# Weight copies moved from VectorE to POOL, and the landing counter moved from POOL to SP

## What was changed

POOL no longer counts landings. After its memsets it runs a loop over all rounds that copies the weights of every slot, with the two waits VectorE had. SP counts the landings: in its issue loop, before it waits for the place of a piece, it forwards the pieces that this wait depends on, and after its last load it forwards the rest. VectorE's loop keeps the cast of slot 2 with its two waits.

```diff
@@ -139,13 +139,25 @@
         def _(sp):
             sp.dma_start(first[:], x_first).then_inc(first_loaded, 16)
             sp.dma_start(short[:], x_short).then_inc(short_loaded, 16)
+
+            def forward(i):
+
+                sp.wait_ge(loaded[i], 16)
+                sp.sem_inc(landed, PIECES[i].n)
+
+            forwarded = 0
             for i, p in enumerate(PIECES):
                 if p.end > RING_CHUNKS:
+                    while PIECES[forwarded].first < p.end - RING_CHUNKS:
+                        forward(forwarded)
+                        forwarded += 1
                     sp.wait_ge(products, ROUND + p.end - RING_CHUNKS)
                 at = p.first % RING_CHUNKS * CHUNK
                 sp.dma_start(ring[:].rearrange("p r c -> p (r c)")[:, at:at + p.n * CHUNK], x_pieces[i]
                              ).then_inc(loaded[i], 16)
             sp.dma_start(last_idx[:], x_last).then_inc(last_loaded, 16)
+            for i in range(forwarded, N_PIECES):
+                forward(i)
 
             for name in ("category", "company", "movie", "decade", "person"):
                 sp.wait_ge(finished[name], 1)
@@ -173,9 +185,14 @@
             nc.gpsimd.memset(column(W_B_COMPANY)[0:B_MOVIE], 1.0).then_inc(masks_set, 1)
             nc.gpsimd.memset(column(W_B_MOVIE)[0:B_MOVIE], 0.0).then_inc(masks_set, 1)
 
-            for i, p in enumerate(PIECES):
-                pool.wait_ge(loaded[i], 16)
-                pool.sem_inc(landed, p.n)
+            pool.wait_ge(masks_set, ROUND + 1 + N_BLOCKS + 6)
+            with pool.Fori(0, N_ROUNDS) as r:
+                for s in range(ROUND):
+                    pool.wait_ge(landed, ROUND * r + s + 1)
+                    pool.wait_ge(products, ROUND * r + s + 1)
+                    nc.gpsimd.tensor_copy(slot_weights[s][:, 0:FACTORS],
+                                          ring[:, r % RING_ROUNDS, s * CHUNK:s * CHUNK + FACTORS].bitcast(F32)
+                                          ).then_inc(weights_set, 1)
 
         @block.scalar
         def _(act):
@@ -222,15 +239,10 @@
 
             def rounds(name):
                 with dve.Fori(ROUNDS_TO[name] - ROUNDS[name], ROUNDS_TO[name]) as r:
-                    for s in range(ROUND):
-                        chunk = ring[:, r % RING_ROUNDS, s * CHUNK:(s + 1) * CHUNK]
-                        dve.wait_ge(landed, ROUND * r + s + 1)
-                        dve.wait_ge(products, ROUND * r + s + 1)
-                        nc.vector.tensor_copy(slot_weights[s][:, 0:FACTORS], chunk[:, 0:FACTORS].bitcast(F32)
-                                              ).then_inc(weights_set, 1)
-                        if s == 2:
-                            nc.vector.tensor_copy(slot_floats[s][:], chunk[:, FACTORS:CHUNK]
-                                                  ).then_inc(converted_by_dve, 1)
+                    dve.wait_ge(landed, ROUND * r + ROUND)
+                    dve.wait_ge(products, ROUND * r + ROUND)
+                    nc.vector.tensor_copy(slot_floats[2][:], ring[:, r % RING_ROUNDS, 2 * CHUNK + FACTORS:3 * CHUNK]
+                                          ).then_inc(converted_by_dve, 1)
 
             def hold(name):
                 dve.wait_ge(products, ROUND * (1 + ROUNDS_TO[name]))
```

## The program it belongs to

```python
B_rows, LF = 512, 64            # N: decade 12, movie 7500, category 32, person 12500, company 2500
decades = norm(d @ W_dec, sum(d, axis=1))
movies = m @ W_mov
decades = norm(decades, sum(m, axis=1))
categories = norm(c @ W_cat, sum(c, axis=1))
persons = norm(p @ W_per, sum(p, axis=1))
companies = norm(q @ W_com, sum(q, axis=1))
return concatenate([decades, movies, categories, persons, companies], axis=1)
```

## The kernel as it stood

| what | before |
|---|---|
| median of 3 runs (range) | 132.19 us (131.95 to 133.16) |
| the profiled execution: time / span | 132.26 us / 130.3 us |
| mean granted TensorE clock | 0.961 of full speed |
| PE / DVE / ACT / POOL busy | 80% / 47% / 53% / 1% |
| hardware DMA queue | 95.5% of 16 engines, 52.70 MB, 404 GB/s |

### Its profile

One profiled execution on the slowest core, in us unless ns is written; L12 is line 12 of the kernel. 1 busy time (PEld: TensorE's weight loads), 2 busy tenths in 40 slices (PEclk: granted clock), 3 DMA queues, 4 the chain that ended last, 5 costly groups with the idle time before them and its releaser, 6 DMA issues.

```text
span 130.3 us, 7668 instructions
## 1 busy us (share of the span) xinstructions
PE 104.3 (80%) x2793; PEld 98.5 (76%) x2793; DVE 61.3 (47%) x257; ACT 69.5 (53%) x118; POOL 1.3 (1%) x23
## 2 busy tenths in 40 slices
PE   1029909993899998993981999799999959999990
PEld 0029809992899997993971999699999949999990
DVE  0010074555456554551556455455555535565542
ACT  3070033773357775773760367577777736676640
POOL 4000000000000000000000000000000000000000
PEclk9999995999689999999998699999999999999999
DMA  4989899898898998989989899999999999999941
GB/s 110 485 373 532 362 441 464 362 532 373 385 520 362 475 430 373 532 362 464 441 373 532 365 419 475 410 407 393 445 453 431 406 414 437 404 420 412 394 170 40
DMA packets 3634, 52.72 MB, mean 404 GB/s; under 512 B 416, under 2 KB 1056, under 8 KB 1840
## 3 DMA queue, kind: packets, MB, share of 16 engines
q1 hardware_dynamic: 3632, 52.70, 95.5%
HBM read 52.04 MB, written 0.66 MB: 404 GB/s over the span
## 4 chain that ended last, share of the span: by engine, by line
PE 51%; DMA 36%; DVE 6%; issue 3%; ACT 1%; DVEq 1%; ACTq 0%; POOLq 0%
PE main_ps L289 45%; DMA ring<-x_piece 31%; DMA first<-x_first 4%; PE b_ps L281 3%; PE a_ps L281 2%; DVE main_ps L221 1%; DVE inverse L209 1%; DVE divisor L208 1%; DVE weights L229 1%; ACT floats L191 0%; ACT short_floats L185 0%; DVE is_zero L207 0%; DVE held_movie L237 0%; DVE held_company L237 0%; DVE floats L232 0%
## 5 line engine op out<-in xcount | busy, mean ns | idle before, releaser
L289 PE MATMUL main_ps<-weights,floats 128*64 128x65 f32 x2736 | 96.2, 231 | 14.2 <-DVE weights L229 9.2
L289 PEld LDWEIGHTS main_ps<-weights,floats 128*64 128x64 f32 x2736 | 91.0, 143 | 19.4 <-ACT floats L191 7.7
L191 ACT CAST floats<-ring 128x512 f32 x114 | 65.5, 616 | 50.8 <-PE main_ps L289 36.1
L229 DVE COPY weights<-ring 128x64 f32 x171 | 33.4, 196 | 47.5 <-PE main_ps L289 30.6
L232 DVE CAST floats<-ring 128x512 f32 x57 | 24.4, 427 | 0.0
L281 PE MATMUL a_ps<-first_weights,first_floats 128*128 128x195 f32 x8 | 2.9, 548 | 7.5 <-ACT short_floats L185 7.5
L281 PEld LDWEIGHTS a_ps<-first_weights,first_floats 128*128 128x128 f32 x8 | 2.5, 330 | 7.8 <-issue 7.8
L221 DVE COPY main_ps<-b_ps 128x260 f32<-128x260 f32 x2 | 0.9, 438 | 9.1 <-PE b_ps L281 9.1
L183 ACT CAST first_floats<-first 128x2048 f32<-128x2048 int32 x1 | 1.9, 1898 | 4.5 <-DMA first<-x_first 4.5
L240 DVE COPY first_weights<-first 128x512 f32<-128x512 f32 x1 | 0.4, 427 | 6.5 <-DMA first<-x_first 6.5
L281 PEld LDWEIGHTS b_ps<-first_weights,first_floats 128*128 128x128 f32 x24 | 3.4, 224 | 0.0
(11 more groups left out here) (33 smaller groups left out, 8.2 us busy)
## 6 DMA issues: line engine op xcount, KB each, us to landing
ring<-x_piece SPq DMA_DIRECT2D x7, 4608.0 KB, 21.5
ring<-x_piece SPq DMA_DIRECT2D x2, 2880.0 KB, 21.0
ring<-x_piece SPq DMA_DIRECT2D x1, 3456.0 KB, 19.5
ring<-x_piece SPq DMA_DIRECT2D x1, 2304.0 KB, 22.1
ring<-x_piece SPq DMA_DIRECT2D x1, 1728.0 KB, 23.0
first<-x_first SPq DMA_DIRECT2D x1, 1280.0 KB, 5.8
ring<-x_piece SPq DMA_DIRECT2D x1, 1152.0 KB, 23.7
ring<-x_piece SPq DMA_DIRECT2D x2, 576.0 KB, 24.7
```

The source lines that it names most:

```text
L191: nc.scalar.copy(slot_floats[s][:], ring[:, r % RING_ROUNDS, s * CHUNK + FACTORS:(s + 1) * CHUNK]).then_inc(converted_by_act, 1)
L229: nc.vector.tensor_copy(slot_weights[s][:, 0:FACTORS], chunk[:, 0:FACTORS].bitcast(F32)).then_inc(weights_set, 1)
L289: last = nc.tensor.matmul(main_ps[h:h + FACTORS, j, :], idx[:, j * P + h:j * P + h + FACTORS], w, start=False, stop=False, skip_group_chec ...
```

## Measured

The edit cost 3.4% of the run time.

| what | after | before, same chip |
|---|---|---|
| median (range), 4 runs each | 137.23 us (136.56 to 138.83) | 132.43 us (131.95 to 133.16) |
| ratio, 95% interval | 1.0342 (1.0305 to 1.0379) | 1 |
| profiled execution: time / span | 136.94 us / 134.7 us | 132.26 us / 130.3 us |
| mean granted TensorE clock | 0.937 | 0.961 |

The change made the kernel 3.4% slower, beyond the range that was predicted. The ratio leaves out one disturbed run, the 138.83 us.

What follows compares the result with a forecast made beforehand. Transfers were taken to bound the middle and TensorE the end; 3.3 us from earlier group starts against some 4 us given back, the rest absorbed by PE's wait, summed to about zero: 132.2 us, range 131.1 to 134.6 us.

Steps and rivals of the forecast that it cites:

- The step that failed: At chunks 16, 32, 48, 64, 96 and 124: issue (0.33 us), 616 ns cast and hops, about 1.1 us, less where PE waits anyway.
- The buffer that was to absorb it: PE's 1.3 us wait before 106.40 us, for a landing at 105.61 us, was to absorb the rest of both sums.
- The sum that held: Mostly ahead of PE's waits for landings: 3.3 us gained against some 4 us given back, expected about zero.
- Earlier group starts: At a group's start POOL readies first weights during VectorE's finishing work; two chunks earlier, about 1.1 us each time, 3.3 in all.
- boundary waits: At six piece boundaries SP forwards a landed piece only after its next issue; some 4 us given back.
- The rival that did not happen: POOL at 0.7 us a chunk adds 5.5 us over the last 37 chunks, about 138 us; slower by over 1%: 0.30.

## Looking back

### Why the prediction was wrong

The main cause, shown twice: SP, which now counts the landings, was held for 4.05 us in the issue of the last chunk's load, and a piece that had already landed (chunks 124 to 133) stayed hidden from all engines. PE stood still for 4.72 us and then ran eight chunks at a granted clock of 0.63. With that piece forwarded ahead of the issue the kernel took 132.29 us. With the last two one-chunk pieces merged into one, and every forward left where it was, the issue took 0.43 us and the kernel 132.75 us: so the issue was long because of the transfers ahead of it, and one fewer was enough, as if the queue had no place for one more. Before the change the kernel took 132.43 us, with the change 137.23 us.

- **The step that failed.** The prediction counted chunk 124 among the boundaries that cost about 1.1 us each: an issue of 0.33 us, a cast, and hops. In front of that boundary there is a second issue, the load of the last chunk, and it took 4.05 us. The 0.33 us had been read from one issue in the middle of the kernel. The trace before held the figure: 4.38 us for this very instruction, harmless only because POOL forwarded.
- **The buffer that was to absorb it.** The kernel before has a 1.3 us wait of PE for the next piece (chunks 134 to 143), which lands at 105.61 us; it was to absorb what remains. It did for a small remainder: with the piece of chunks 124 to 133 forwarded first, PE came to chunk 124 only at 101.13 us after a wait of 0.62 us, and the kernel was level with before. A wait of 4.72 us and a further 1.8 us by the clock, together 6.5 us, were too much for it: chunk 134 came 4.9 us later (111.3 against 106.40 us), and nothing behind it gives time back, since PE is busy to the end.
- **The sum that held.** Earlier group starts against boundary waits were put at 3.3 us gained and some 4 us given back, about zero. Up to the moment when SP's last piece goes out, PE's waits in the stream came to 12.8 us before, 15.3 us with SP's forwards alone (VectorE keeping the copies) and 11.9 us with both halves of the change: 2.5 us given back and 3.4 us gained. The piece went out at 99.2, 103.48 and 98.81 us. What the waits leave of these distances is mostly PE's own work, which took 70.19, 71.75 and 70.42 us up to there, the longest time where the granted clock was 0.50 for 6.8 us on end; the prediction says nothing of the clock.
- **The rival that did not happen.** POOL was feared to need more than PE's 0.55 us a chunk. Its copy took 250 ns, and PE's last 40 chunks took 21.36 us, 0.534 us each, no slower than before.

What stays open is what the queue counts. The long issue ended at 103.24 us with the change, 103.93 us before and 103.10 us where the piece was forwarded first and the issue began only at 100.38 us. Each time that is about 1.7 us ahead of the landing of chunks 134 to 143, which came at 105.0, 105.61 and 104.8 us. With SP's forwards alone and the copies on VectorE the same issue began at 103.86 us, 1.8 us ahead of that landing (105.7 us), and took 0.43 us. So a place seems to come free at a certain point while a piece is being moved, before it has landed; no run counted the parts. The Trainium skill (DMA: Bandwidth & Descriptors, section Queues, rings and completion order) says that one transfer is split over up to 16 rings whose descriptors are consumed in ring order; places that open partway through a piece agree with that.

### What to carry to other kernels

A sequencer that issues transfers is a poor place for a signal that others wait for: here one issue held it for 4.05 us, and the forward behind it in program order was late. Before work is moved to an engine, read the longest of that engine's instructions in the trace and where it lies, not the median of one kind. An instruction that is long and harmless today is a cost as soon as someone depends on what follows it.

### What the runs showed of the hardware

- The issue of one and the same 256 KB load took 4.38 us before, 4.05 us with the change and 2.72 us with a piece forwarded ahead of it, in a kernel whose pieces are 288 to 4608 KB. Merging two of these pieces into one, with the same bytes, brought it from 4.05 to 0.43 us.
- VectorE's casts of 128x512 took 427 ns on average before and 461 ns beside POOL's copies; with SP forwarding the landings and no copies on POOL it was 427 ns again. A copy that began with a cast at 23.91 us took 519 ns, against a median of 236 ns, while that cast took 427 ns. The Trainium skill (SBUF — State Buffer, section SBUF: two separate sides) says that VectorE in a two-port mode and GpSimd share a pair of ports, and that whichever starts first has it for its whole instruction while the other is blocked. That copy agrees with it; the casts lost less, the longest taking 505 ns.
- The granted clock was 0.63 in the 6.1 us after PE had stood still for 4.72 us, and 1.00 where the wait was 0.62 us.
